# Zero products among the first attention's maxima and in the last norm, and its output projection in pieces

**Profile.** How to read it: one execution, slowest core, us unless ns; L and a number is a source line. 1 busy time by engine, 2 the same in 40 slices (tenths; PEclk the granted TensorE clock), 3 DMA queues, 4 the chain that set the end, 5 groups by cost and what they waited for, 6 DMA issues and landing times.

```text
span 831.9 us, 30514 instructions; the slowest of 8 cores (819.6 to 831.9 us)
## 1 busy us (share of the span) xinstructions
PE 731.2 (88%) x10528; PEld 457.1 (55%) x10528; DVE 583.0 (70%) x975; ACT 567.1 (68%) x1149; POOL 371.2 (45%) x333
## 2 busy tenths in 40 slices
PE   4779898888998998989989999899989987899974
PEld 3424333345565665756656666666656665566652
DVE  4657667507987887778878877668777785567732
ACT  3304565787788787887878868688687785568723
POOL 9503123253575544555436445364453544334430
PEclk9657999999999999999999999899999998799986
DMA  3237100017565464655546546365454754335410
GB/s 101 67 65 193 56 2 2 13 30 219 173 189 153 135 186 136 189 155 132 173 130 189 156 124 171 104 188 158 130 154 113 211 138 124 93 83 168 132 34 14
DMA packets 90653, 103.64 MB, mean 125 GB/s; under 512 B 10884, under 2 KB 80516, under 8 KB 90244
## 3 DMA queue, kind: packets, MB, share of 16 engines
q1 hardware_dynamic: 90504, 101.69, 43.9%
HBM read 24.06 MB, written 1.55 MB: 31 GB/s over the span
## 4 chain that ended last, share of the span: by engine, by line
PE 68%; issue 7%; DVE 7%; ACT 6%; DMA 5%; POOL 4%; SPq 3%; DVEq 0%; ACTq 0%; POOLq 0%
PE pqk L1265 10%; PE pattn L1344 7%; PE pscore L1316 7%; PE py L1355 7%; PE pqk L1295 6%; PE a_pacc L529 4%; DMA rinv<-rinvc 4%; PE pattn L1329 3%; PE a_pG L474 3%; PE a_pS L494 3%; PE pqk L1363 2%; PE px L1363 2%; PE px L1400 2%; DVE a_halfmax L379 2%; PE px L1379 2%
## 5 line engine op out<-in xcount | busy, mean ns | idle before, releaser
L886 POOL TENSOR_TENSOR prob<-prob,rec 128x320 f32<-128x320 f32 (+2 forms) x96 | 103.2, 1074 | 296.5 <-DVE rec L1003 296.5
L882 POOL TENSOR_TENSOR rot<-rot,swp 128x640 f32<-128x640 f32 (+5 forms) x96 | 145.8, 1519 | 17.6 <-DVE swp L967 17.6
L967 DVE TENSOR_TENSOR rot<-raw,table 128x640 f32<-128x640 f32 (+5 forms) x96 | 104.4, 1087 | 26.1 <-ACT raw L1141 26.1
L442 ACT ACTIVATE a_work<-a_pS 128x544 f32<-128x544 f32 x118 | 67.6, 624 | 66.7 <-PE a_pS L494 66.6
L978 DVE SCALAR_TENSOR_TENSOR qkn<-rinv,rot 128x640 f32<-128x640 f32 (+5 forms) x96 | 86.3, 899 | 31.2 <-DMA rinv<-rinvc 28.5
L1149 ACT ACTIVATE lnss<-pqk,epsc 128x320 f32<-128x320 f32 (+5 forms) x96 | 50.1, 522 | 82.1 <-PE pqk L1295 81.3
L985 DVE TENSOR_REDUCE negm<-pscore 128x5 f32<-128x320 f32 (+2 forms) x96 | 46.0, 479 | 66.6 <-PE pscore L1316 65.8
L1265 PE MATMUL pqk<-x_high,wqk_high 128*128 128x320 f32 (+5 forms) x192 | 78.7, 410 | 14.7 <-DVE x_low L919 11.8
L379 DVE TENSOR_REDUCE a_halfmax<-a_pG 128x1 f32<-128x512 f32 x102 | 68.3, 690 | 27.1 <-PE a_pG L474 26.5
L967 DVE TENSOR_TENSOR swp<-swp,table 128x640 f32<-128x640 f32 (+5 forms) x96 | 79.0, 823 | 8.0 <-DMA swp<-raw 7.5
L1355 PE MATMUL py<-ot,wo 128*128 128x320 f32 (+4 forms) x192 | 78.6, 493 | 1.6 <-ACT ot L1175 1.6
(11 more groups left out here) (159 smaller groups left out, 1607.4 us busy)
## 6 DMA issues: line engine op xcount, KB each, us to landing
swp<-raw SPq DMA_DIRECT2D x112, 160.0 KB, 2.3
rinv<-rinvc SPq DMA_DIRECT2D x112, 160.0 KB, 2.9
vb<-va SPq DMA_DIRECT2D x52, 192.0 KB, 2.9
raw_w<-in_w_qk SPq DMA_DIRECT2D x48, 128.0 KB, 2.5
vb<-va SPq DMA_DIRECT2D x32, 128.0 KB, 2.4
raw_w<-in_w_v SPq DMA_DIRECT2D x24, 128.0 KB, 2.4
wo<-in_w_oB SPq DMA_DIRECT2D x24, 128.0 KB, 2.9
swp<-raw SPq DMA_DIRECT2D x16, 192.0 KB, 2.9
```

Source lines behind the costliest of these rows:

```text
L442: nc.scalar.activation(prob[:, n % NPROB, :].rearrange("p (c n) -> p c n", c=C), chunks(score_tile(n)), ACT.Exp, scale=SCALE_A).then_inc(e ...
L882: nc.gpsimd.tensor_tensor(rot[:, u % 2, :, 0:n], rot[:, u % 2, :, 0:n], swp[:, u % 2, :, 0:n], ALU.add).then_inc(rotated, 1)
L886: nc.gpsimd.tensor_tensor(prob_view(u), prob_view(u), by_column(rec, u), ALU.mult).then_inc(prob_ready, 1)
L967: nc.vector.tensor_tensor(dst[:, u % 2, :, 0:n], src[:, u % 2, :, 0:n], table[:, which:4:2, lo:hi], ALU.mult).then_inc(done, 1)
```

**Timings so far.**

| | before |
|---|---|
| time, median of 3 runs | 836.71 us (836.2 to 897.61) |
| profiled execution, its own time | 833.43 us |
| its span, slowest core (core 5) | 831.9 us (cores 819.6 to 831.9) |
| mean granted TensorE clock, core 5 | 0.943 of 2.4 GHz |

**Reference program.**

```python
x = L0_attn_x                                # (4, 1024, 128) f32
xn = _layernorm(x)
x = x + attn(xn, w_q, w_k, w_v, w_o) + ffn(xn, ...)

def attn(x, ...):      # 16 heads of 8, rope on q and k
    coefs = softmax(q @ k.T / sqrt(8))       # over all keys
    coefs = where(causal, coefs, 0)          # masked after the softmax
    return (coefs @ v).reshape(B, S, H) @ w_o.T

def ffn(x, ...):       # six layers
    for i in range(6):
        x = attn_layer(shift_tokens(x), ...) + x   # 16 heads of 64, windows of 32, l2 norm, rotary, softmax
        x = ffn_layer(shift_tokens(x), ...) + x    # layer norm, W1, a * gelu(gate), W2
    return x
```

**Change tried.** It adds a tile of zeros, `idle_in`, set by a memset on GpSimd, and products of it (128x128 stationary, 512 columns, bf16) into PSUM tiles that are free: two ahead of every second tile of the first maxima from the fifth on, six ahead of the turn of the maxima, four behind it and twelve ahead of the first scores. In the last slots the eight products of the output projection (four groups of heads, two halves of the queries) leave their two blocks and are issued one or two at a time from slot `NU + 2` to `NU + 4`, and eight products of the mask with the identity follow; VectorE's addition of the projection moves from slot `NU + 2` to `NU + 5`.

```diff
@@ -186,6 +186,7 @@
         v_others = misc[:, 3 * P + KT:3 * P + KT + 1]
         total, mean, var, rstd, lnvar = (sb(n, [P, KT]) for n in ("a_total", "a_mean", "a_var", "a_rstd", "a_lnvar"))
         epsc = sb("a_eps", [P, 1])
+        idle_in = sb("a_idle_in", [P, BANK], BF16)
 
         work = sb("a_work", [P, 3 * 2 * S])
         dev = work[:, 0:KT * D].rearrange("p (t d) -> p t d", t=KT)
@@ -205,7 +206,7 @@
         chunks = lambda t: t[:, :].rearrange("p (c n) -> p c n", c=C)[:, :, 0:CHA]
 
         const_in, rope_in, w_in, x_in = sem("a_const_in"), sem("a_rope_in"), sem("a_w_in"), [sem("a_x_in0"), sem("a_x_in1")]
-        eps_set, zeroed, ones_set = sem("a_eps_set"), sem("a_zeroed"), sem("a_ones_set")
+        eps_set, zeroed, ones_set, idle_set = sem("a_eps_set"), sem("a_zeroed"), sem("a_ones_set"), sem("a_idle_set")
         mean_scaled = sem("a_mean_scaled")
         summed, centred, lnvar_done, rstd_done, xn_ready = (sem(n) for n in ("a_summed", "a_centred", "a_lnvar_done", "a_rstd_done", "a_xn_ready"))
         half_of = lambda part: slice(part * KT // 2, (part + 1) * KT // 2)
@@ -299,6 +300,7 @@
 
         def gpsimd(pool, split_low):
             nc.gpsimd.memset(epsc[:, :], EPS).then_inc(eps_set, 1)
+            nc.gpsimd.memset(idle_in[:, :], 0.0).then_inc(idle_set, 1)
             nc.gpsimd.memset(qs[:, :], 0.0).then_inc(zeroed, 1)
             nc.gpsimd.memset(ks[:, :], 1.0).then_inc(zeroed, 1)
             nc.gpsimd.memset(vs[:, :, :, :], 0.0)
@@ -531,12 +533,19 @@
                 if half == 1:
                     last.then_inc(valued, 1)
 
+            def keep_busy(bank, products):
+
+                for _ in range(products):
+                    nc.tensor.matmul(bank, idle_in[:, 0:P], idle_in[:, :], start=True, stop=True, skip_group_check=True)
+
             def first_maxima(t, c):
 
                 if t == GROUP - 1:
                     pe.wait_ge(v_ready, 1)
                 if t >= GROUP:
                     pe.wait_ge(first_used, t - GROUP + 1)
+                    if c == 0 and t % 2 == 0:
+                        keep_busy(first_tile(t)[:, 0:BANK], 2)
                 for i in range(GROUP) if t == MAXIMA - 1 else (t % GROUP,):
                     of_head = slice(i * LANE, i * LANE + DA)
                     rows, q0 = (slice(i * OWN, (i + 1) * OWN), FULL * P) if t == MAXIMA - 1 else (slice(0, P), t // GROUP * P)
@@ -550,6 +559,7 @@
                 last = nc.tensor.matmul(pS0[:, t * P:(t + 1) * P], xnt[:, t * P:(t + 1) * P], w[:, 4 * D:5 * D],
                                         start=True, stop=True)
             last.then_inc(v_proj, 1)
+            pe.wait_ge(idle_set, 1)
             pe.wait_ge(rotated, 2)
             for t in range(0, MAXIMA - 1, 2):
                 for c in range(KC):
@@ -557,7 +567,10 @@
                     first_maxima(t + 1, c)
             for c in range(KC):
                 first_maxima(MAXIMA - 1, c)
+            pe.wait_ge(first_used, MAXIMA - GROUP + 1)
+            keep_busy(pS1[:, 0:BANK], 6)
             g_step("turn", 0, 0)
+            keep_busy(pS1[:, 0:BANK], 4)
             for g in range(NG):
                 if g == 0:
                     pe.wait_ge(stacks_in[0], NDMA_STACK)
@@ -573,6 +586,8 @@
 
                     before = (g - (kt == 0), (kt - 1) % KT) if g or kt else None
                     eighths(0, 3)
+                    if g == kt == 0:
+                        keep_busy(pS1[:, 0:BANK], 12)
                     score(g, kt, 0)
                     score(g, kt, 1)
                     eighths(3, 5)
@@ -674,6 +689,7 @@
         HALF = P // 2
         HALVES_OF_X = ((0, HALF, 0), (HALF, P, 1))
         LAST_SLOT = NU + 8
+        LAST_FFN_SCALED = NU + 5
 
         FILLS = 2
         NV = [2 * n for n in V_TILES]
@@ -1081,7 +1097,7 @@
                     split_high_tokens(f + C)
                 if soft is not None:
                     below_maximum(soft)
-                if s == NU + C:
+                if s == LAST_FFN_SCALED:
 
                     dve.wait_ge(last_in, 32)
                     for c in range(C):
@@ -1400,6 +1416,29 @@
                     last = nc.tensor.matmul(px[:, 0:CH[f]], w2[:, l % 2, j, :], hid[:, j, 0:CH[f]], start=(j == 0), stop=(j == NJ - 1))
                 last.then_inc(f_down, 1)
 
+            def out_of_first(c, g):
+
+                if c == g == 0:
+                    pe.wait_ge(last_in, 32)
+                    pe.wait_ge(a_normed, NG)
+                    pe.wait_ge(ln_done, NU)
+                    pe.wait_ge(v_taken, V_AT[NF])
+                cols = slice(0, CH[-2]) if c == 0 else slice(CH[-2], W)
+                last = nc.tensor.matmul((pq, pk)[c][:, 0:CH[NF - C + c]], wo_a[:, g, :], oa[:, g, cols], start=(g == 0),
+                                        stop=(g == NG - 1), skip_group_check=True)
+                if g == NG - 1:
+                    last.then_inc(fin, 1)
+
+            def keep_busy(products):
+
+                pe.wait_ge(below_ready, NU)
+                for _ in range(products):
+                    nc.tensor.matmul(pscore[:, 0:COLUMNS[-1] * KB], identb[:, :],
+                                     mask[:, 0, 0:COLUMNS[-1], :].rearrange("p b n -> p (b n)"), start=True, stop=True,
+                                     skip_group_check=True)
+
+            LAST_TURN = NU + 2
+
             for s in range(LAST_SLOT + 1):
                 new, soft, ending, leaving = units_of(s, 0, 2, 3, 4)
                 former_new, former_ending = units_of(s - 1, 0, 3)
@@ -1418,6 +1457,8 @@
                         pregate(f, j)
                 if former_ending is not None:
                     values(former_ending)
+                if s == LAST_TURN + 1:
+                    out_of_first(0, 1)
                 if new is not None:
                     project_q(new)
                 if s == 0:
@@ -1426,6 +1467,9 @@
                     score(soft)
                 if leaving is not None:
                     project_out(leaving)
+                if s == LAST_TURN + 1:
+                    out_of_first(0, 2)
+                    out_of_first(0, 3)
                 if (f := at_ffn(s, 6)) is not None:
                     if new is not None:
                         pe.wait_ge(raw_ready, 2 * s + 2)
@@ -1435,16 +1479,25 @@
                     sum_squares(new)
                 if ending is not None:
                     turn(ending)
+                if s == LAST_TURN:
+                    out_of_first(0, 0)
                 if fills > 0:
 
                     pe.wait_ge(raw_ready, 2 * s + 2)
                     project_values(n, pq)
                 if (f := at_ffn(s, 3)) is not None:
                     mean(f)
+                if s == LAST_TURN + 1:
+                    out_of_first(1, 0)
+                    out_of_first(1, 1)
                 if (f := at_ffn(s, 5)) is not None:
                     pregate(f, 0)
                 if (f := at_ffn(s, 4)) is not None:
                     variance(f)
+                if s == LAST_TURN + 2:
+                    out_of_first(1, 2)
+                    out_of_first(1, 3)
+                    keep_busy(8)
                 if fills > 1:
 
                     if s // NP >= 2:
@@ -1452,18 +1505,6 @@
                     if s % NP:
                         pe.wait_ge(v_taken, n)
                     project_values(n + 1, px)
-                if NU <= s < NU + C:
-
-                    pe.wait_ge(last_in, 32)
-                    pe.wait_ge(a_normed, NG)
-                    pe.wait_ge(ln_done, NU)
-                    pe.wait_ge(v_taken, V_AT[NF])
-                    c = s - NU
-                    cols = slice(0, CH[-2]) if c == 0 else slice(CH[-2], W)
-                    for g in range(NG):
-                        last = nc.tensor.matmul((pq, pk)[c][:, 0:CH[NF - C + c]], wo_a[:, g, :], oa[:, g, cols], start=(g == 0),
-                                                stop=(g == NG - 1))
-                    last.then_inc(fin, 1)
 
         return sync, gpsimd, vector, scalar, tensor, first_split_low, first_split_high
```

**Effect.** Run time went up by 0.77%.

| | before | after |
|---|---|---|
| time, median of 20 runs each | 837.37 us (830.8 to 897.61) | 848.34 us (837.5 to 897.44) |
| ratio, after to before | | 1.0077, interval 1.0044 to 1.0110 |
| profiled execution, its own time | 833.43 us | 838.32 us |
| its span, slowest core | 831.9 us (819.6 to 831.9) | 836.8 us (828.5 to 836.8) |
| mean granted clock, slowest core | 0.943 | 0.945 |

The account below looks back on a forecast made before the run. The prediction took the kernel as bound by a chain through all engines, with TensorE's clock part of it where the change acts. Its sum was 836.7 - 2.6 - 2.5 = 831.6 us; predicted 832 us, range 826 to 839.

Parts of the forecast that it names:

- the zero products in the maxima loop: First attention's maxima loop: VectorE already occupied 3.49 of 4 us, so a full clock can win little there; no term in the sum.
- the way to the other side: Zero-product pairs fail to raise the maxima's clock, costing 12 times 0.5 us; other blocks 2 us, end wins nothing: 841 us.
- The condition: In the first attention's maxima, the pairs of zero products do not raise the clock from its lower level, 0.50.
- The gain in the first key tiles: First attention's scores: first two key tiles took 12.5 us at the lower clock, the next two 8.2; 3.5 of 4.3 taken.
- The delay ahead of them: Ahead of the first scores: 0.5 us for 12 zero products, 0.4 for the GpSimd memset, leaving a gain of 2.6 us.
- The products at 55.50: Taken as the first products of group 0, waiting at 55.50 us for the stacks to land before the scores can start.
- The end: Output projection leaving the chain, 1 us, plus norm matmuls and gates at held clock, 1.5 of 2.8 us: 2.5 us.

**Why the prediction was wrong.**

The kernel was forecast at 832 us, 0.6% less, and became 0.8% slower.

- **The step that failed: the zero products in the maxima loop.** The forecast said that VectorE was already occupied 3.49 of 4 us there, so that a full clock could win little, and put the pairs of zero products in that loop (two of 128 rows and 512 columns ahead of every second tile) at nothing in its sum. They are the main cause of the outcome. With only these pairs added to the kernel before, it took 1.0144 times as long (interval 1.0102 to 1.0186), about 12 us, and the first scores began at 73.0 us instead of 59.1. With everything but these pairs it took 0.9929 (0.9900 to 0.9957), about 6 us less. They had been named as the way to the other side, as 12 products of 0.5 us, 6 us; the code issues 14, in seven pairs. The condition was right: the clock stayed at 0.50 throughout the maxima. The cost was mis-sized: a step of the loop took 4.68 us instead of 2.61, and the seven pairs put off the turn of the maxima by 13.4 us (68.61 against 55.23 with the pairs left out). The 841 us given for that way lie near the outcome (837.4 times 1.0077 is 843.8) by luck: the pairs cost twice what it had, and the end, which it took at nothing, won 5.0 us.
- **What that size missed.** TensorE was not busy in a row before: the passes of one tile pair, on 8 rows each in their own quarter of the array, ran while the next pair's had begun, four passes of 0.86 us per tile in a pitch of 2.61 us. In these traces a product on all 128 rows starts when all of them are out, and none begins before it is over. That makes 3.72 us for the passes instead of 2.61, 1.11 us of lost overlap, and 0.96 us for the two products. With the products cut to 32 columns the pitch was still 3.88 us (3.72 and 0.16); with 512 columns on the tile's own 8 rows it was 2.95 us. The Trainium skill, "TensorE: Matmul & The Clock Gate", Part 3, says that products in different row groups run concurrently in the array; the traces agree, with 2.61 us for what takes 3.72 us without the neighbours, and add that one product on all rows ends that. A busy share of 1.0 of TensorE hid it, as it counts overlapping products once.
- **The gain in the first key tiles** of the first attention's scores was forecast at 3.5 us. From the first scores to layer 1 the change took 122.3 us instead of 125.5: 3.2 us. The size was right. The delay ahead of them was set at 0.9 us, 0.5 for the twelve products and 0.4 for the memset; the blocks of six and four products had no term in the sum. With the pairs left out the first scores came at 60.9 us instead of 59.1: 1.8 us. The turn of the maxima came at 55.23 us instead of 53.80, of which the memset on GpSimd is 0.47 (the first values were taken at 27.20 us instead of 26.73) and the rest, 0.96, comes with the six products, at the lower clock; from the turn to the scores 0.4 us were added. Left from this part, without the pairs: 1.2 us (layer 1 at 183.4 instead of 184.6) instead of 2.6. The products at 55.50, which the forecast took for the first of the first group of heads, are maxima of the next group; nothing in the sum hangs on it.
- **The end** (the first attention's output projection in pieces, products that hold the clock up in the last norm) was forecast at 2.5 us, 1.5 of it in the norm. From the last new pair's squares to the end it was 5.0 us (44.2 to 39.1, medians of the cores), 3.7 of it from the norm's mean on (21.0 to 17.3), where on six cores of eight the chain's products ran at full clock. Direction right, size too small. On the two other cores, one of them the slowest, the clock had fallen in the slots ahead of the norm, and they took 43.5 us. With only this part of the change the ratio was 0.9941 (0.9854 to 1.0028), which by itself shows no gain, and the profile showed 2.5 us.

The sum by the trace: first scores 15.5 us later, 3.2 us back in the first attention, 5.0 us back at the end, +7.3 us; the ratio gives 6.4 us. The median core ends only 4.1 us later, as some 3 us came back in the layers between, for which no cause is shown.

**What to carry to other kernels.**

Products that only keep the clock up belong into pauses where no other product is in flight. In this loop of packed small products they ended the packing, and more than half of their price was the overlap lost (1.11 of 2.07 us), the rest their own length. Before adding one, compare the pitch of the loop with the time from the first pass of a step to the end of its last: where the pitch is shorter (2.61 against 3.72 us here), a filler on all rows costs the difference as well. Confined to the 8 rows of one of the tiles the filler cost 0.34 us a step, but the clock stayed at 0.50 with it, so in this loop no filler paid.

**What was not expected of the hardware.**

In the kernel before, TensorE was occupied without a pause from 29 to 52 us by 8-row products at the granted clock of 0.50. With two 128-row products added in each 4.7 us it was occupied up to 66 us, still at 0.50, and the clock rose only between 68 and 70 us, behind the tile that four heads share and six dense products. The Trainium skill, "TensorE: Matmul & The Clock Gate", Part 1, says that the low clock is the default and that activity of the array releases it; read by the profile's busy share of 1.00 the clock should have risen in the maxima. It did not in these traces, and the measurement decides: here the profile's busy share did not tell when the clock would rise. The same six products and their neighbours raised it between 54 and 56 us when the pairs were left out.

In the last slots the clock of the same program fell on some cores and held on others of one execution: 0.50 on core 2 and 1.00 on core 5 from 36 us ahead of their end, with 43.5 and 38.7 us from the last new pair's squares to the end. From 786.1 to 799.8 us the two cores issued the same products within 0.05 us of each other; then the same product takes, on core 2,

```profile
799.84 1.44 PE L1371 MATMUL py<-ot,wo 128*128 128x320 f32 x2
```

and on core 5

```profile
799.80 0.81 PE L1371 MATMUL py<-ot,wo 128*128 128x320 f32 x2
```

so what TensorE had done just before does not tell the two apart. What does was not tried.
